# Attention layer: norm guards folded into the multiplications, row features on ScalarE, pixel scaling and part of the column terms on GpSimd

### What does this kernel compute?

```python
def _rms(x, g):                      # over the channels
    n = jnp.sqrt(jnp.sum(x * x, axis=1, keepdims=True))
    return x / jnp.maximum(n, 1e-12) * g.reshape(gshape) * jnp.sqrt(jnp.asarray(x.shape[1], x.dtype))

def _axial_attn(q_ft, k_ft, v_map, rep, ...):
    q = jnp.einsum('hdc,bcq->bhqd', Wq..., _rms(q_ft, gq))
    k = jnp.einsum('hdc,bck->bhkd', Wk..., _rms(k_ft, gk))
    v = jnp.einsum('hdc,bckr->bhkrd', Wv..., _rms(v_map, gv)); v_sum = v.sum(axis=3)
    ...                              # softmax over k and 4 memory keys, times v_sum, times Wo
row_ft, col_ft = x.mean(axis=3), x.mean(axis=2)
row_attn = _axial_attn(row_ft, col_ft, x.transpose(0, 1, 3, 2), ...)
col_attn = _axial_attn(col_ft, row_ft, x, ...)
out = einsum(Wr1, row_attn)[:, :, :, None] + einsum(Wr2, col_attn)[:, :, None, :]

x = x + _L0_conv_ref(_gn(x), ...)
x = x + _L1_conv_ref(_gn(x), ...)    # the change lies here
```

### Which lines change?

Four things change, all in `attention`. The guards of the norms (a maximum with 1e-12 before the reciprocal) go: the root gets a bias of 1e-30, and a minimum with 1e12 rides in the multiplication that uses the reciprocal. The row features are made by ScalarE straight from the row sums, not by VectorE from a copy. GpSimd scales both halves of a chunk with one `tensor_scalar` each (a one-element multiplication stands ahead of the two), where one half took two passes. For pieces 2 and 3, GpSimd adds the column terms in six parts, from a copy in SBUF that VectorE makes of them; a part follows each of its first six chunks, and VectorE adds the row terms behind it.

```diff
     PIECES = ((0, slice(0, 4 * UB * CB)), (1, slice(0, 4 * UB * CB)), (0, slice(4 * UB * CB, H)), (1, slice(4 * UB * CB, H)))
+    THIRDS = (H - 4 * UB * CB) // (UB * CB)
+    TINY, MOST = 1e-30, 1e12
     KEYS = 68
...
-        raw = sb("raw", [HC, 2, W])
+        columns = sb("columns", [HC, 2, W])
+        after = sb("after", [HC, RING + 1])
+        tiny = sb("tiny", [128, 1])
...
             wait(eng, "turn_mm", N * UNITS + 2 * c + 2 - 2 * RING)
-            rows = lambda m: x[:, k, m].rearrange("p h w -> p (h w)")[:, CPX * c:CPX * c + CPX]
-            over = lambda a: cols[:, k, a, 0:1].broadcast_to([HC, CPX])
-            eng.tensor_tensor(xn[:, slot, 0], rows(0), over(3), ALU.mult).then_inc(S["xn_scaled"], 1)
-            eng.tensor_scalar(xn[:, slot, 1], rows(1), cols[:, k, 3, 1:2], cols[:, k, 1, 1:2], ALU.mult, ALU.add)\
-                .then_inc(S["xn_made"], 1)
-            wait(eng, "xn_scaled", N * CHUNKS + c + 1)
-            eng.tensor_tensor(xn[:, slot, 0], xn[:, slot, 0], over(1), ALU.add).then_inc(S["xn_made"], 1)
+            eng.tensor_tensor(after[:, slot:slot + 1], after[:, RING:RING + 1], after[:, RING:RING + 1], ALU.mult)
+            for m in range(2):
+                eng.tensor_scalar(xn[:, slot, m], x[:, k, m].rearrange("p h w -> p (h w)")[:, CPX * c:CPX * c + CPX],
+                                  cols[:, k, 3, m:m + 1], cols[:, k, 1, m:m + 1], ALU.mult, ALU.add).then_inc(S["xn_made"], 1)
+
...
+                def add_columns(s, p, N, a):
+
+                    m, rows = PIECES[p]
+                    part = slice(rows.start + UB * CB * a, rows.start + UB * CB * a + UB * CB)
+                    if a == 0:
+                        wait(pool, "columns_copied", N + 1)
+                    ins = nc.gpsimd.tensor_tensor(x[:, s, m, part], x[:, s, m, part], columns[:, m]
+                                                  .rearrange("p (o w) -> p o w", o=1).broadcast_to([HC, UB * CB, W]), ALU.add)
+                    if a == THIRDS - 1:
+                        ins.then_inc(S["col_added%d" % p], 1)
 
                 def step(it, j, prep, turn, weigh, attend):
-                    if turn:
-                        for c in range(CHUNKS):
+                    i = it * 4 + (j - 1)
+                    for c in range(CHUNKS):
+                        if turn:
                             normalised(pool, it, j, c)
+                        if j >= 2 and c < 2 * THIRDS:
+                            add_columns((j - 2) % 4, 2 + c // THIRDS, i - 1, c % THIRDS)
+                    if isinstance(it, int) and j == images:
+                        for c in range(2 * THIRDS):
+                            add_columns((j - 1) % 4, 2 + c // THIRDS, i, c % THIRDS)
 
                 schedule(pool, step)
...
                             wait(pe, "o_made", i + 1)
+                            wait(pe, "columns_copied", i)
...
-                    elif u == 0:
-                        wait(act, "n_sqrt", 2 * n + 2)
+                    if u % (UNITS // 2) == 0:
+                        wait(act, "n_sqrt", 2 * n + 1 + u // (UNITS // 2))
...
-                        nc.scalar.activation(nrm[:, part], n2[:, part], ACT.Sqrt).then_inc(S["n_sqrt"], 1)
+                        nc.scalar.activation(nrm[:, part], n2[:, part], ACT.Sqrt, bias=tiny[0:PX, 0:1]).then_inc(S["n_sqrt"], 1)
...
+                    if weigh:
+                        wait(act, "fetched", n + 1)
+                        wait(act, "qk_mm", i + 1)
+                        half, at = half_and_place(it, j)
+                        for m in range(2):
+                            ins = nc.scalar.activation(feat[:, m, 0, :], sums[:, m, half, :, bass.ds(at, 1)]
+                                                       .rearrange("p h o -> p (h o)"), ACT.Identity,
+                                                       scale=cols[:, j % 4, 0, m:m + 1], bias=cols[:, j % 4, 1, m:m + 1])
+                        ins.then_inc(S["f_made"], 1)
...
                         wait(dve, "n_sqrt", 2 * N + 1 + g)
-                        nc.vector.tensor_scalar(nrm[:, part], nrm[:, part], 1e-12, None, ALU.max).then_inc(S["n_max"], 1)
-                        wait(dve, "n_max", 2 * N + 1 + g)
                         nc.vector.reciprocal(nrm[:, part], nrm[:, part]).then_inc(S["n_inv"], 1)
                         wait(dve, "n_inv", 2 * N + 1 + g)
...
-                        nc.vector.tensor_tensor(row_places(g), which(0, UB), inv(UB), ALU.mult)\
+                        nc.vector.scalar_tensor_tensor(row_places(g), inv(UB), MOST, which(0, UB), ALU.min, ALU.mult)\
                             .then_inc(S["weighted"], 1)
-                        nc.vector.tensor_tensor(column_places(g), which(UB, W), inv(W), ALU.mult)\
+                        nc.vector.scalar_tensor_tensor(column_places(g), inv(W), MOST, which(UB, W), ALU.min, ALU.mult)\
                             .then_inc(S["weighted"], 1)
 
                     def add(s, p, N):
                         m, rows = PIECES[p]
-                        nc.vector.scalar_tensor_tensor(x[:, s, m, rows], x[:, s, m, rows], bias[:, m:m + 1], along_rows(p),
-                                                       ALU.add, ALU.add).then_inc(S["row_added%d" % p], 1)
+                        if p >= 2:
+                            wait(dve, "col_added%d" % p, N + 1)
+                        ins = nc.vector.scalar_tensor_tensor(x[:, s, m, rows], x[:, s, m, rows], bias[:, m:m + 1],
+                                                             along_rows(p), ALU.add, ALU.add)
+                        if p >= 2:
+                            ins.then_inc(S["added%d" % p], 1)
+                            return
+                        ins.then_inc(S["row_added%d" % p], 1)
                         wait(dve, "row_added%d" % p, N + 1)
                         nc.vector.tensor_tensor(x[:, s, m, rows], x[:, s, m, rows], along_columns(p), ALU.add)
...
                         wait(dve, "fn_sqrt", i + 1)
-                        nc.vector.tensor_scalar(fn[:], fn[:], 1e-12, None, ALU.max).then_inc(S["fn_max"], 1)
-                        wait(dve, "fn_max", i + 1)
                         nc.vector.reciprocal(fn[:], fn[:]).then_inc(S["fn_inv"], 1)
                         wait(dve, "fn_inv", i + 1)
                         wait(dve, "qk_mm", i + 1)
-                        nc.vector.tensor_tensor(Q[:, :, 0:W], pq[0:HID, 0, 2 * W:4 * W].rearrange("p (t w) -> p t w", t=2),
-                                                fn[:].rearrange("p (t w) -> p t w", t=2), ALU.mult).then_inc(S["qk_made"], 1)
+                        nc.vector.scalar_tensor_tensor(Q[:, :, 0:W], fn[:].rearrange("p (t w) -> p t w", t=2), MOST,
+                                                       pq[0:HID, 0, 2 * W:4 * W].rearrange("p (t w) -> p t w", t=2),
+                                                       ALU.min, ALU.mult).then_inc(S["qk_made"], 1)
                         for h in range(HEADS):
                             r = slice(DH * h, DH * h + DH)
-                            nc.vector.tensor_tensor(K[r, :, h, 0:W],
-                                                    pq[r, 0, 4 * W:6 * W].rearrange("p (t w) -> p t w", t=2),
-                                                    fn[r, :].rearrange("p (t w) -> p t w", t=2), ALU.mult)\
+                            nc.vector.scalar_tensor_tensor(K[r, :, h, 0:W], fn[r, :].rearrange("p (t w) -> p t w", t=2), MOST,
+                                                           pq[r, 0, 4 * W:6 * W].rearrange("p (t w) -> p t w", t=2),
+                                                           ALU.min, ALU.mult)\
                                 .then_inc(S["qk_made"], 1)
-                    if weigh:
-                        half, at = place(0)
-                        nc.vector.tensor_copy(raw[:], sums[:, :, half, :, bass.ds(at, 1)]
-                                              .rearrange("p m h o -> p m (h o)")).then_inc(S["rows_in"], 1)
...
-                    if weigh:
-
-                        wait(dve, "fetched", n + 1)
-                        wait(dve, "rows_in", n + 1)
-                        for m in range(2):
-                            ins = nc.vector.tensor_scalar(feat[:, m, 0, :], raw[:, m], cols[:, k, 0, m:m + 1],
-                                                          cols[:, k, 1, m:m + 1], ALU.mult, ALU.add)
-                        ins.then_inc(S["f_made"], 1)
                     if turn:
                         weigh_half(n + 1, 0)
                     if attend:
                         wait(dve, "term_mm", i + 1)
+                        wait(dve, "col_added3", i)
+                        nc.vector.tensor_copy(columns[:], terms[:, 1]).then_inc(S["columns_copied"], 1)
```

(33 more changed lines are left out.)

### What did one profiled run look like?

The page is one execution under the profiler, slowest core; times in us unless marked ns, Lnnn a source line. Parts: engine busy times, 40 slices in busy tenths (PEclk is TensorE's granted clock), DMA queues, the critical chain, the costliest instruction groups (busy, mean ns, idle before and its releaser), DMA issues. The chain is left out here.

```text
span 5625.8 us, 129292 instructions
## 1 busy us (share of the span) xinstructions
PE 4815.2 (86%) x46030; PEld 3661.4 (65%) x46030; DVE 4628.4 (82%) x6465; ACT 3873.1 (69%) x11442; POOL 2478.3 (44%) x1776
## 2 busy tenths in 40 slices
PE   5799899889899898898899899958888888888886
PEld 2566566566666665665666666647878787777876
DVE  3688878788888788788888878868899888988898
ACT  3677777677777777776777777746666667666764
POOL 3333333333333333333333333346666666666663
PEclk7899999999999999999999999979999999999998
DMA  4688788788788887788888888576777767777775
GB/s 133 108 157 154 145 147 155 139 152 146 146 149 150 149 153 146 145 153 145 152 146 149 151 147 155 102 132 159 168 169 172 166 164 169 169 168 172 165 172 134
DMA packets 1278144, 851.00 MB, mean 151 GB/s; under 512 B 1207839, under 2 KB 1208729, under 8 KB 1276848
## 3 DMA queue, kind: packets, MB, share of 16 engines
q1 hardware_dynamic: 1277456, 841.77, 75.2%
HBM read 517.98 MB, written 320.95 MB: 149 GB/s over the span
## 5 line engine op out<-in xcount | busy, mean ns | idle before, releaser
L467 POOL TENSOR_TENSOR c_toep<-c_toep,c_minus 56x2352 f32<-56x2352 f32 x192 | 790.2, 4116 | 2275.6 <-DMA c_toep<-khat 2275.6
L588 ACT ACTIVATE c_xhat<-c_pa 64x252 f32<-64x252 f32 (+1 forms) x3456 | 1387.9, 402 | 574.6 <-PE c_pa L490 544.4
L520 PE MATMUL c_pd<-c_prodT,c_inv 128*112 128x448 f32 x3072 | 1384.9, 574 | 134.4 <-DVE c_prodT L707 134.4
L603 ACT ACTIVATE c_prod<-c_pb,c_scale_of 128x224 f32<-128x224 f32 (+1 forms) x2304 | 889.9, 446 | 393.5 <-PE c_pb L507 378.5
L490 PE MATMUL c_pa<-c_fwd,s_x 114*64 114x168 f32 x12288 | 1117.5, 313 | 29.0 <-DMA s_x<-c_below 26.2
L507 PEld LDWEIGHTS c_pb<-c_toep,c_xhat 120*64 120x64 f32 x16128 | 856.1, 138 | 415.1 <-issue 398.2
L507 PE MATMUL c_pb<-c_toep,c_xhat 120*64 120x112 f32 x16128 | 1003.8, 263 | 142.3 <-ACT c_xhat L588 107.7
L1047 PE MATMUL t_psum<-t_weights,t_xT 112*96 112x140 f32 x7168 | 1039.5, 289 | 1.2 <-ACT t_vfeat L1175 1.0
L490 PEld LDWEIGHTS c_pa<-c_fwd,s_x 114*64 114x64 f32 x12288 | 821.7, 138 | 301.8 <-issue 273.6
L1047 PEld LDWEIGHTS t_psum<-t_weights,t_xT 112*96 112x96 f32 x7168 | 894.9, 168 | 7.0 <-issue 1.6
L520 PEld LDWEIGHTS c_pd<-c_prodT,c_inv 128*112 128x112 f32 x3072 | 492.5, 180 | 609.8 <-issue 554.3
(11 more groups left out here) (138 smaller groups left out, 5039.8 us busy)
## 6 DMA issues: line engine op xcount, KB each, us to landing
c_toep<-khat SPq DMA_DIRECT2D x192, 882.0 KB
s_x<-in_x SPq DMA_DIRECT2D x192, 784.0 KB, 6.0
x<-s_x SPq DMA_DIRECT2D x192, 784.0 KB, 11.1
t_x<-x SPq DMA_DIRECT2D x128, 672.0 KB, 5.6
out<-t_x SPq DMA_DIRECT2D x128, 672.0 KB, 4.6
t_x<-x SPq DMA_DIRECT2D x128, 504.0 KB, 4.5
out<-t_x SPq DMA_DIRECT2D x128, 504.0 KB, 4.4
c_toep<-khat SPq DMA_DIRECT2D x192, 147.0 KB
```

The costliest lines, as they stand in the source:

```text
L467: nc.gpsimd.tensor_tensor(lower[:, :, :, 0], upper[:, :, :, 1], minus[0:W].rearrange("p (u v) -> p u v", u=1).broadcast_to([W, U, W]), ALU ...
L520: mm = pe.matmul(pd[0:KP, k % 2, 0:VP // 2 * HB], inv[:, 2 * vh + r, :], prodT[:, VP // 2 * part:VP // 2 * part + VP // 2, vh + r, :], sta ...
L588: ins = nc.scalar.activation(dst, src, ACT.Copy)
L603: ins = nc.scalar.activation(dst, src, ACT.Copy, scale=scale_of[:, s:s + 1])
```

### How long did it take before?

| what | value |
|---|---|
| time, median of 3 (lowest, highest) | 5625.3 us (5616.08, 5630.4) |
| the profiled execution: its own time, its span | 5627.6 us, 5625.8 us |
| TensorE, VectorE, ScalarE, GpSimd busy in the whole span | 86%, 82%, 69%, 44% |
| the same from 3800 to 5400 us, from the windows | 83%, 89%, 68%, 65% |
| granted TensorE clock from 3800 to 5400 us | 0.94 to 0.96 |
| DMA engines busy from 3800 to 5400 us | 72 to 73% |
| norm guard for q and k (VectorE L1294), one an image | 791 ns |
| norm guard for the pixels (VectorE L1262), two an image | 459 ns each |

### What did the forecast say?

The prediction took TensorE to become the limit in attention once VectorE fell to 20 us an image. Waits won of 2.9 us less 1.4 us of new wait gave 1.5 us an image, 95 us over 64 images: 5530 us, range 5460 to 5605.

### Did it help?

The kernel now needs 2.8% more time.

The kernel after the change took 5780.2 us (median of 4; 5777.5 to 5783.0), the kernel before 5621.7 us beside it. The ratio is 1.028, with a 95% interval of 1.026 to 1.030: slower by some 158 us, or 2.5 us for each of the 64 images. The profiled execution has a span of 5775.4 us.

The account below looks back on a forecast made before the run.

Parts of the forecast that it names:

- VectorE loses about 6 us an image and TensorE becomes the limit: Attention layer: VectorE falls from 26.0 to 20 us an image, leaving TensorE, busy 24.4 us an image, as the limit.
- the sum: Attention layer: 2.9 us of TensorE waits won less 1.4 us of new wait, about 1.5 us an image.
- TensorE's waits for keys and squares: TensorE in attention: waits of 45.6 and 34.9 us in 48 images, counted among those that can be won back.
- GpSimd's new wait: Ahead of chunk 1, GpSimd's first column part awaits the previous step's column terms; TensorE stops 1 to 2 us in most steps.
- TensorE's stops at the turn of the loop: TensorE in attention: the rest of its idle time, mostly at the turn of the loop, stays.
- The step that failed first: TensorE in attention: net of 2.9 us waits won less 1.4 us new wait, with busy time left at 24.4 us an image.
- The transposed scores would come earlier: TensorE's wait for ScalarE's scores, 59.6 us in 48 images, can be won back, as the exponential no longer follows late VectorE.
- The two feature rows: ScalarE in attention: making them takes about 0.5 us, which takes back some of the earlier scores.
- A gain of 1.5 us an image from VectorE's relief: Attention layer: net gain of about 1.5 us an image, 95 us over 64 images.
- The strongest way to a slower kernel: GpSimd's column parts delay transposes at two more chunks: 2.6 us more an image, 5695 us; chance of slower 0.09.

### Why was the prediction wrong?

The prediction was 5530 us, faster; the kernel took 5780.2 us, ratio 1.028. The main cause: the change opens a new gap in TensorE's work at the start of each step (GpSimd's column parts, which wait for the step before, stand ahead of the chunks that TensorE needs next) and nearly doubles the one ahead of the transposed scores, and TensorE often runs at 1.2 instead of 2.4 GHz in the laps behind them (a lap is its work on two blocks of pixels, 14 to an image). From 4000 to 5400 us, in the attention stage, its granted clock fell from 0.95 to 0.88, its busy time for the same instructions rose from 24.1 to 26.2 us an image, and that is 2.1 of the 2.6 us by which an image got longer. With idle multiplications put into the gaps, and every wait left in place, the kernel took 5638.0 us: 142 of the 158 us were back, at a clock of 0.98, which is above that of the kernel before. With the column terms alone put back on VectorE, and so the new gap gone, it took 5610.0 us. The cleanest pair: with the column parts moved behind later chunks it took 5642.4 us, and with six idle multiplications more, which left the gap ahead of the scores at 2.26 us, 5527.2 us.

The prediction said 1.5 us an image won, and 2.6 us were lost. Two of its steps make up the difference: TensorE's busy time, taken as unchanged, rose by 2.1 us, and the wait for the scores, taken as 1.2 us won, grew by 1.0.

- **VectorE loses about 6 us an image and TensorE becomes the limit: right.** VectorE's busy time fell to 18.8 us an image (834.7 us for 44.4 images) where the sum had 20. TensorE's waits for keys and squares, 45.6 and 34.9 us before or 1.7 us an image, vanished.

- **GpSimd's new wait costs TensorE 1 to 2 us in most steps, 1.4 on average: the mechanism right, the size near for an uneven reason.** GpSimd cannot scale chunk 1 (a chunk is eight rows of an image) until the column terms of the step before are copied. In the step read from the trace TensorE stopped for 1.09 us at the third unit of transposes and 1.86 us at the fifth, 2.95 us in all, more than forecast: a part took 1.13 us and not 0.94, and the two scalings of chunk 2 took 2.44 us instead of 1.41. But TensorE's stops at the turn of the loop, taken as unchanged, got shorter. Both together grew by 1.1 us an image (93.8 and 37.3 us after, 11.2 and 79.2 us before), so the sum's 1.4 came out near by luck. What this wait cost beyond its own length is the next point: with the column parts behind later chunks, the same work in another place, 138 us came back.

- **The step that failed first: a wait was priced as idle time only.** The sum set 2.9 us of waits won against 1.4 us of new wait, and left TensorE's busy time at its 24.4 us without a reason. Idle time did end up near the old: 4.8 us an image before, 5.3 after. But before, it lay in shorter stops. In a step of the trace before, the laps behind the stop for the scores (1.02 us) took 1.19 and 1.15 us and the terms 0.81 us, at full clock. In the step read after the change, the stops of 2.26 us at the scores and of 1.86 us at the fifth unit were each followed by laps of 1.7 to 1.8 us, the first also by terms of 1.42 us; the one of 1.09 us between them was not. Over 4000 to 5400 us, 24 stops of 1.75 to 2.5 us stood before the change, 8 of them followed by half clock, and 68 after it, 44 of them followed by half clock. This is one of the things the Trainium skill describes in "TensorE: Matmul & The Clock Gate", Part 1 (The HAM clock gate): "the default state is throttled, and activity releases the throttle". The trace agrees: 0.50 from 4480 to 4482 us behind the first gap, 1.00 again from 4484 to 4488 us, after TensorE had worked from 4479.0 to 4484.5 us without a stop.

- **The transposed scores would come earlier and their wait, 1.2 us an image, be won back: wrong.** It grew to 2.2 us. ScalarE's stretch up to the copy of the scores became the longer chain once TensorE came to it without its earlier stops: in the step read from the trace ScalarE has hardly any idle time from its copy of v (4468.8 us) to that of the scores (4478.3 us). The two feature rows, 0.94 us an image instead of the estimated 0.5, lie in it. With the features alone put back on VectorE the wait was 1.4 us and the time 5698.2 us. This is also why the change without its column part gains nothing (5610.0 us, ratio 0.999): the waits won were lost at the scores and in the slow laps behind them.

- **A gain of 1.5 us an image from VectorE's relief: not there in this kernel, and in part in two others.** With the column parts behind later chunks and the features back on VectorE the kernel took 5551.4 us, 0.986 of before or 1.2 us an image less. With the parts moved, the features left on ScalarE and six idle multiplications ahead of the scores it took 5527.2 us, 0.982; there the clock was 0.98, so that part of the gain is clock that the kernel before lacked.

- **The strongest way to a slower kernel** that was named, GpSimd's parts holding up the transposes at more chunks for 2.6 us an image more, had the right place but the wrong mechanism: TensorE's idle time rose by 0.5 us an image, its busy time by 2.1.

Why the two scalings of chunk 2 take a us longer can be read from the trace. VectorE's larger weight instruction (112x784), which takes 0.96 us and reads two operands from SBUF, ran in the middle of them. From 4000 to 5400 us, 46 of GpSimd's 617 scalings overlap it by over 0.1 us, and took 1.73 us in the mean; none of the other 571 took over 0.90 us. With the column terms back on VectorE, 38 overlap it and took 1.47 us, and none of the others over 0.86. The Trainium skill, in "GPSIMD Engine Reference", Specifications, says that GpSimd's way to SBUF is shared with VectorE and that VectorE instructions with two SBUF inputs contend for it. The trace agrees; no run moved that instruction away.

What stays open: some stops of 1.75 to 2.5 us were followed by half clock and others of the same length were not, so the length alone does not decide it, and no run separates what else does.

### What carries over to other kernels?

When TensorE becomes the limit, look at how its idle time is cut, not only at its sum: here a stop of 2.26 us cost itself and then ran the next laps at half clock, while one of 1.02 us in the same place cost only itself. Of the stops of 1.75 to 2.5 us, 44 of 68 went like the first, and of those of 0.75 to 1.3 us before the change all 37 like the second. Work that waits for the end of a step should not stand, in an engine's order of work, ahead of work that the next step needs at once; moving GpSimd's parts behind chunks 3 to 5 was worth 138 us. When one engine is relieved, walk the chains of the others again: two feature rows of 0.47 us, put on ScalarE, cost 82 us, as its chain to the scores had become the longer one.

### What did the runs show of the hardware that was not expected?

Idle multiplications on TensorE made the kernel faster, twice: 5780.2 to 5638.0 us with thirteen of them an image, and 5642.4 to 5527.2 us with six, with the granted clock from 0.88 to 0.98 and from 0.90 to 0.98.

The clock was at half in the laps behind a gap of 2.26 us; behind a stop of 1.02 us in the same place, in the kernel before, it was not. Filled with six idle multiplications, a gap of 2.26 us left the lap behind it at 1.19 us, where it took 1.67 us behind the empty gap.

Nearly the same total of idle time went with very different speeds: 4.8 us an image at a clock of 0.95 before the change, 5.3 us at 0.88 after it.

A GpSimd scaling of 0.72 us took 1.73 us in the mean beside VectorE's 112x784 weight instruction of 0.96 us.
